# A transformer layer on eight cores: proj moved one block behind fc and into seven products, fc into seven products two blocks earlier

### What does this kernel compute?

```python
x = x + attn(layernorm(x), w_qkv, w_o)   # softmax over an axis of length 1: every weight is 1,
                                         # so attn is one row per sequence: (sum of rows) wv^T wo^T
xn = layernorm(x)
h = xn @ absmean(W_fc).T                 # [4096 rows, 1024] x [1024, 4096], weights in {-1, 0, 1}
h = gelu(h, approximate=False)
h = layernorm(h, ln_w, ln_b)             # over 4096
x = x + h @ absmean(W_proj).T            # [4096 rows, 4096] x [4096, 1024]
# absmean(W): sign(W) * min(round(|W| / (mean(|W|) + 1e-6)), 1)
```

### Which lines change?

- proj of block p runs between the fc matmuls of block p + 1 (of block 7: behind the last fc), in slots of eight matmuls of 512 columns. Block 0 is as before. Block 1 takes eight plain products of quarters, blocks 2 to 7 take seven.
- Left factors (high and low f16 parts, of sums of quarters of gelu(h) scaled by ln_w) are made by ScalarE and VectorE in buffers EF, stored to DRAM (`gfac`) and loaded back into a ring of four entries, together with their part of the right factors (`qfac`), which are stored there once. The 256 KB and 512 KB parts of an entry serve two slots.
- fc runs in seven products from block 2 on. Block 1's fc is plain and has no proj beside it. The sums of weights that seven products need are made beside proj 0, fc 1 and fc 2.
- Each finished product is added from PSUM straight into the rows of the output (`read`), with the signs that the right factors carry; before, a row group was read once.
- The second sequence's attention (row sums, weighting, products with wv and wo) moves from the proj of blocks 1 and 2 to the fc of blocks 1, 2 and 3.

```diff
-NF = 3
-LS = lambda b: 1024.0 if b <= NF else 256.0
-J_SUM = 12
+LS = lambda b: 1024.0 if b <= 1 else 256.0
+WS = 4.0
...
+    dgf = nc.dram_tensor("gfac", [2, 7, 4, 128, 2, 1024], F16, kind="Internal").ap()
+    dqf = nc.dram_tensor("qfac", [8, 4, 128, 2048], F8, kind="Internal").ap()
...
-        GG = at("GG", [128, 4 + NJ, 2, 256], F16, big)
-        QS = at("QS", [128, 3, 16, 512], F8, big + 36864)
+        QS = at("QS", [128, 3, 16, 512], F8, big)
+        C1 = [at(f"C1_{k}", [128, 2, 512], F32, big + 24576 + 8192 * k) for k in range(2)]
+        C2 = [at(f"C2_{k}", [128, 2, 512], F32, big + 28672 + 8192 * k) for k in range(2)]
+        SQ = at("SQ", [128, 2, 512], F32, big + 40960)
+        AR = at("AR", [128, D], F32, big + 57344)
+        RG = [at(f"RG{k}", [128, 2, 2, 2, 256], F16, big + 65536 + 6144 * k) for k in range(4)]
+        RQ = [at(f"RQ{k}", [128, 4, 512], F8, big + 69632 + 6144 * k) for k in range(4)]
...
+        PLAIN = [(0, 0, 0, True, None), (1, 1, 0, False, (0, 0)), (0, 3, 1, True, None), (1, 2, 1, False, (0, 1)),
+                 (3, 0, 0, True, None), (2, 1, 0, False, (1, 0)), (3, 3, 1, True, None), (2, 2, 1, False, (1, 1))]
+        SEVEN = [(0, 0, 0, True, (0, 0)), (1, 1, 1, True, (0, 0)), (6, 6, 0, False, (0, 1)), (4, 5, 1, True, (1, 1)),
+                 (3, 4, 0, False, (1, 1)), (5, 2, 1, False, (0, 1)), (2, 7, 0, False, (1, 0))]
+        products = lambda p: PLAIN if p == 1 else SEVEN
+        first_bank = lambda p: 0 if p == 1 else p % 2
+        done_before = lambda p: sum(len(products(i)) for i in range(1, p))
+        reads_before = lambda p, k=0: (sum(2 * sum(x[4] is not None for x in products(i)) for i in range(1, p))
+                                       + 2 * sum(x[4] is not None for x in products(p)[:k]))
+        entries_before = lambda p: sum(4 * len(products(i)) for i in range(1, p))
...
+        def slots_behind(b, c):
+            if b < 2:
+                return 0
+            start = 6 if b == 2 else 2 * entries_before(b - 1)
+            inner = 2 * entries_before(b) - 8 - start
+            return start + inner * (c + 1) // 56
...
+            def store_factor(n, k):
+                s, par = n % 8, (n // 8 + 1) % 2
+                first, count, step = {0: (0, 1, 1), 1: (1, 2, 1), 2: (3, 2, 1), 3: (5, 2, 1)}[k]
+                if n < 8 and k == 2:
+                    step = 3
+                    first = 0
+                sync.wait_ge(v_e[k], made_before(n, k) + 1)
+                if s == 0 and n >= 16 and k == 0:
+                    sync.wait_ge(p_rr, entries_before(n // 8))
+                sync.dma_start(out=dgf[par, first:first + (count - 1) * step + 1:step, s // 2, :, s % 2, :]
+                               .rearrange("x p e -> p x e"),
+                               in_=EF[k][:].rearrange("p x s i t -> p x (s i t)")).then_inc(d_ef[k], 16)
...
+            def load_entry(p, e):
+                k, q = (e - entries_before(p)) // 4, (e - entries_before(p)) % 4
+                f, w = products(p)[k][0:2]
+                if e == 0:
+                    sync.wait_ge(p_proj, 4)
+                    sync.wait_ge(*sums_stored(8, 0))
+                    sync.wait_ge(*sums_stored(8, 1))
+                    sync.wait_ge(d_qf, 256)
+                if e >= 4:
+                    sync.wait_ge(p_rr, e - 3)
+                pair = {0: 0, 1: 1, 2: 1, 3: 2, 4: 2, 5: 3, 6: 3}[f]
+                if p == 1 and f in (0, 3):
+                    pair = 2
+                sync.wait_ge(d_ef[pair], 16 * (made_before(8 * (p - 1) + 2 * q + 1, pair) + 1))
+                sync.dma_start(out=RG[e % 4][:].rearrange("p c s i t -> p (c s i t)"),
+                               in_=dgf[p % 2, f, q].rearrange("p c e -> p (c e)")).then_inc(d_rr[e % 4], 16)
+                sync.dma_start(out=RQ[e % 4][:].rearrange("p i d -> p (i d)"), in_=dqf[w, q]).then_inc(d_rr[e % 4], 16)
...
+            def store_sums(i):
+                gpsimd.wait_ge(v_ts, i + 1)
+                gpsimd.dma_start(out=dqf[4:8, i // 2, :, 1024 * (i % 2):1024 * (i % 2) + 1024].rearrange("k p e -> p k e"),
+                                 in_=sums_of_proj(i)[:].rearrange("p k i d -> p k (i d)")).then_inc(d_ts[ts_place(i)], 16)
+            def store_quarter(k, j0, d0):
+                for q in range(4):
+                    gpsimd.dma_start(out=dqf[k, q].rearrange("p (i d) -> p i d", i=4),
+                                     in_=QP[:, j0 + 4 * q:j0 + 4 * q + 4, d0:d0 + 512]).then_inc(d_qf, 16)
...
+            def hi(n, k):
+                if k == 0:
+                    scalar.wait_ge(a_w, 4 * (n - 8) + 2)
+                elif k == 1:
+                    scalar.wait_ge(a_w, 4 * (n - 8) + 4)
+                elif k == 2:
+                    scalar.wait_ge(v_m1, n - 7)
+                else:
+                    scalar.wait_ge(v_m2, n - 7)
+                if made_before(n, k):
+                    scalar.wait_ge(d_ef[k], 16 * made_before(n, k))
+                C = (C1 if k in (0, 2) else C2)[n % 2]
+                if k == 0:
+                    scalar.activation(out=EF[0][:, 0, 0, :, :], in_=C[:, :, 0:256], func=AF.Copy).then_inc(a_h, 1)
+                else:
+                    scalar.activation(out=EF[k][:, :, 0, :, :], in_=quarters(C[:]), func=AF.Copy).then_inc(a_h, 1)
...
+            for o in range(NJ):
+                n = o // 4
+                if o == 0:
+                    tensor.wait_ge(a_hi, 8)
+                    tensor.wait_ge(v_lo, 8)
+                    tensor.wait_ge(v_uvs, 1)
+                    tensor.wait_ge(v_pf, 3)
+                if n >= 1 and o % 4 == 0:
+                    tensor.wait_ge(a_g1, n)
+                if n >= 1 and o % 4 == 2:
+                    tensor.wait_ge(a_g21, n)
+                last = None
+                for d in range(8):
+                    for s in range(2):
+                        last = tensor.matmul(out=F[o % 4], lhsT=QF[:, tile_of(o), 128 * d:128 * d + 128],
+                                             rhs=LT[:, s, d, :],
+                                             start=(d == 0 and s == 0), stop=(d == 7 and s == 1))
+                last.then_inc(p_fc, 1)
...
+            def bank_is_free(p, k, g):
+                half = (first_bank(p) + products(p)[k][2]) % 2
+                if products(p)[k][3]:
+                    before = [i for i in range(k) if (first_bank(p) + products(p)[i][2]) % 2 == half]
+                    if before:
+                        tensor.wait_ge(v_r, reads_before(p, before[-1]) + g + 1)
+                    elif p > 1:
+                        before = [i for i, x in enumerate(products(p - 1)) if (first_bank(p - 1) + x[2]) % 2 == half]
+                        tensor.wait_ge(v_r, reads_before(p - 1, before[-1]) + g + 1)
+                    else:
+                        tensor.wait_ge(v_pf, 4)
+                    if not any((first_bank(p) + products(p)[i][2]) % 2 == half for i in range(k)) and products(p)[k][2] == 1:
+                        tensor.wait_ge(v_rc3, p + 1)
+                elif products(p)[k - 2 if p > 1 else k - 1][4] is not None:
+                    tensor.wait_ge(v_r, reads_before(p, k - 2 if p > 1 else k - 1) + g + 1)
+            def proj_slot():
+                e = slot[0] // 2
+                p = next(p for p in range(1, NB) if e < entries_before(p + 1))
+                k, q, g = (e - entries_before(p)) // 4, (e - entries_before(p)) % 4, slot[0] % 2
+                opens = products(p)[k][3]
+                if g == 0:
+                    tensor.wait_ge(d_rr[e % 4], 32 * (e // 4 + 1))
+                if q == 0:
+                    bank_is_free(p, k, g)
+                last = None
+                for c in range(2):
+                    for i in range(2):
+                        for t in range(2):
+                            last = tensor.matmul(out=bank_of(p, k, g), lhsT=RG[e % 4][:, c, t, i, 128 * g:128 * g + 128],
+                                                 rhs=RQ[e % 4][:, 2 * c + i, :],
+                                                 start=(opens and q == 0 and c == 0 and i == 0 and t == 0),
+                                                 stop=(q == 3 and c == 1 and i == 1 and t == 1),
+                                                 skip_group_check=True)
+                if g == 1:
+                    last.then_inc(p_rr, 1)
+                elif q == 3:
+                    last.then_inc(p_pr, 1)
+                slot[0] += 1
...
+            for b in range(2, NB):
+                d_bank, c_bank = FB[:, 0:512], FB[:, 512:1024]
+                a_of = lambda m: FB[:, 1024 + 512 * (m % 2):1536 + 512 * (m % 2)]
+                proj_until(slots_behind(b, -1))
                 for s in range(8):
-                    n = 8 * (b - NF - 1) + s
-                    a_bank = fcb(b)[:, 1024 + 512 * (n % 2):1536 + 512 * (n % 2)]
+                    n = 8 * (b - 1) + s
+                    m = n - 8
+                    f = 7 * (b - 2)
                     if s == 0:
```

(281 more changed lines are left out.)

1365 lines of the change are left out of this document (665 added, 700 removed).

### What did one profiled run look like?

The page is one execution under the profiler, slowest core; times in us unless marked ns, Lnnn a source line. Parts: engine busy times, 40 slices in busy tenths (PEclk is TensorE's granted clock), DMA queues, the critical chain, the costliest instruction groups (busy, mean ns, idle before and its releaser), DMA issues.

```text
span 1873.8 us, 27345 instructions; the slowest of 8 cores (1869.5 to 1873.8 us)
## 1 busy us (share of the span) xinstructions
PE 1801.6 (96%) x10138; PEld 993.3 (53%) x10138; DVE 1263.9 (67%) x1925; ACT 567.8 (30%) x738; POOL 34.0 (2%) x67
## 2 busy tenths in 40 slices
PE   7199999999999998999999999999999999999999
PEld 3144444444444444444445677467764777467764
DVE  5888846677678786368774777657774777645653
ACT  0379761133034321022230233313331233313320
POOL 0000000000000000000000000000000000000000
PEclk9589999999999999999999999999999999999999
DMA  9956695300542008400203001210113001110002
GB/s 295 338 176 180 184 292 154 113 1 1 155 160 91 1 8 234 141 12 23 68 1 113 24 23 57 79 68 1 46 46 112 24 24 57 34 68 1 1 1 79
DMA packets 54867, 163.35 MB, mean 87 GB/s; under 512 B 6224, under 2 KB 20688, under 8 KB 52816
## 3 DMA queue, kind: packets, MB, share of 16 engines
q1 hardware_dynamic: 45664, 128.57, 22.0%
q0 software_dynamic: 9072, 33.03, 5.0%
HBM read 130.12 MB, written 31.46 MB: 86 GB/s over the span
## 4 chain that ended last, share of the span: by engine, by line
PE 84%; DVE 5%; DMA 5%; DVEq 2%; issue 2%; ACT 2%; SPq 1%; ACTq 0%; POOLq 0%
PE FB L720 21%; PE FB L868 10%; PE PB L868 10%; PE PB L825 9%; PE PB L671 9%; PE FB L686 6%; PE PB L686 6%; PE FB L671 6%; PE PB L741 3%; PE FB L615 2%; DMA WF<-wf 2%; PE FB L741 1%; DMA XE<-x 1%; DMA XR<-wv 1%; DMA out<-XE 1%
## 5 line engine op out<-in xcount | busy, mean ns | idle before, releaser
L720 PE MATMUL FB<-LT,QF 128*128 128x512 f16 x2048 | 447.6, 379 | 0.4 <-DVE XE L1052 0.3
L720 PEld LDWEIGHTS FB<-LT,QF 128*128 128x128 fp8e4 x2048 | 200.2, 98 | 242.3 <-issue 1.3
L825 PE MATMUL PB<-QP,G 128*128 128x512 fp8e4 x1024 | 223.8, 381 | 1.4 <-DVE XE L1076 1.4
L479 ACT ACTIVATE GTQ<-FB 128x512 f32<-128x512 f32 x128 | 76.0, 594 | 356.6 <-PE FB L720 239.8
L671 PE MATMUL PB<-QP,GG 128*128 128x512 fp8e4 x768 | 178.0, 379 | 0.0
L686 PE MATMUL FB<-QP,GG 128*128 128x512 fp8e4 x768 | 166.8, 379 | 0.0
L825 PEld LDWEIGHTS PB<-QP,G 128*128 128x128 f16 x1024 | 100.5, 98 | 123.6 <-issue 4.7
L686 PEld LDWEIGHTS FB<-QP,GG 128*128 128x128 f16 x768 | 74.9, 98 | 89.5
L868 PE MATMUL PB<-LTW,QF 128*128 128x256 f16 x1024 | 117.5, 273 | 2.2 <-DVE C L1494 1.3
L671 PEld LDWEIGHTS PB<-QP,GG 128*128 128x128 f16 x768 | 75.1, 98 | 81.6
L671 PE MATMUL FB<-QP,GG 128*128 128x512 fp8e4 x512 | 117.7, 379 | 0.0
(11 more groups left out here) (228 smaller groups left out, 2137.2 us busy)
## 6 DMA issues: line engine op xcount, KB each, us to landing
XR<-wp SPq DMA_DIRECT2D x64, 512.0 KB, 5.7
XR<-x SPq DMA_DIRECT2D x48, 512.0 KB, 5.6
XE<-x POOLq DMA_DIRECT2D x32, 512.0 KB, 3.6
out<-XE POOLq DMA_DIRECT2D x31, 512.0 KB, 2.9
WF<-wf SPq DMA_DIRECT2D x15, 1024.0 KB, 32.0
blocks<-TR SPq DMA_DIRECT2D x28, 512.0 KB, 2.8
XR<-blocks SPq DMA_DIRECT2D x112, 128.0 KB, 3.0
XS<-x SPq DMA_DIRECT2D x12, 512.0 KB, 11.9
```

The lines of the kernel that those rows point to most:

```text
L479: scalar.activation(out=GT(c), in_=F[j % 4], func=AF.Gelu, scale=1.0 / LS(b)).then_inc(a_gelu, 1)
L720: last = tensor.matmul(out=F[j % 4], lhsT=QF[:, j, 128 * d:128 * d + 128], rhs=LT[:, s, d, :], start=(d == 0 and s == 0), stop=(d == 7 and ...
L825: last = tensor.matmul(out=P[tg % 2][:, 512 * hh:512 * hh + 512], lhsT=G[:, j, s, 128 * tg:128 * tg + 128], rhs=QP[:, j, 512 * hh:512 * hh ...
```

### How long did it take before?

| | us |
|---|---|
| median of 3 executions | 1879.23 |
| range | 1877.14 to 1941.74 |
| profiled execution, its span | 1873.8 |
| cores in it | 1869.5 to 1873.8 |
| PE busy | 1801.6 (96%) |
| PE weight loads busy | 993.3 (53%) |
| DVE busy | 1263.9 (67%) |
| ACT busy | 567.8 (30%) |
| DMA | 163.35 MB, mean 87 GB/s |

### Faster or slower?

The edit cost 8.6% of the run time.

| | before | after |
|---|---|---|
| median, us | 1879.88 | 2039.96 |
| range, us | 1877.14 to 1941.74 | 2038.07 to 2043.62 |
| span of the profiled execution | 1873.8 | 2042.1 |
| PE busy | 1801.6 (96%) | 1756.4 (86%) |
| DVE busy | 1263.9 (67%) | 1451.7 (71%) |

The kernel is slower: ratio after to before 1.0861, 95% interval 1.0845 to 1.0877. In some executions of every kernel here the cores of one die show a lower granted clock and the time is some per cent longer, as in the 1941.74; the ratios and the times of the experiments are those of the other executions. TensorE's busy time fell by 45.2 us and its idle time rose from 72.2 to 285.7, by 213.5: together the 168.3 us between the two spans.

A forecast was written before the change was run, and what follows sets the result against it. TensorE was taken to bound the kernel from the first fc on. 1879 us, minus 99 shed by TensorE, plus 34 of stalls, gave 1814, or 1808 if the backlogs overlap; range 1784 to 1846.

The forecast's parts named there:

- The saving: TensorE over the whole kernel: 84 us less from proj of six blocks, 15 from fc of blocks 2 and 3; 99 us.
- nearly all idle time before lay in the first 130 us: TensorE in the kernel before: nearly all its idle time lies in the first 130 us, which the change leaves alone.
- VectorE's sum: VectorE per block: additions about 14.7 us in each of eight steps, plus bank reads, residual rows, ln2 and factors; some 175 us.
- It fits: VectorE's 175 us fit in TensorE's 202 per block, but not in block 1, and barely in blocks 2 and 3.
- it fits too: DMA traffic of about 45 MB per block, 220 GB/s, fits, since the queues moved about 310 GB/s while busy.
- The way to the other side: Factor stores one step late in one ordered queue, TensorE waiting 12 us more per block: about 1890 us; slower had 0.06.
- 10 us of stall: Block 1, where fc stands alone (112 us) and VectorE has about 120 plus 13 for factors: 10 us of stall.
- 216 and 10 of stall: Block 2: VectorE about 205 us of TensorE's 216, with the second sequence's attention and last weight sums; 10 us of stall.
- 202 and 6: Block 3: VectorE about 195 us of TensorE's 202, with the second sequence's attention and last weight sums; 6 us of stall.

### Why was the prediction wrong?

The forecast was 1808 us and a gain; the kernel took 2040.

**Main cause.** At the end of each block TensorE runs dry. The change took away what hid the moves, the transposed rows of the next block that go out to DRAM and back before its fc can start: behind an fc stood 62 us of its own proj, now 10 us of the one before. At a later boundary TensorE waited twice for entries, 7.05 and 7.39 us, while SyncE stood 15.5 us behind the write of the last row group. With the moves left out the kernel took 1928 us in place of 2040, 112 of the 232 us between the forecast and the result, and a later block fell from 223 to 203 us at the same 213 GB/s. Putting the moves on a queue of their own gave 27 of these 112; what remains is the round trip itself, which the next fc's factors wait for, and the moves' own share of the traffic.

**The saving was nearly right.** I said TensorE sheds 99 us. With the moves out, half of each entry loaded, the sums on 32 columns and the last entries loaded first, the kernel took 1863 us, and the same 10522 matmuls were busy 1712.7 us, 89 less than before, at a clock of still only 0.963, and 195.7 us in a later block, where I had 202. That nearly all idle time before lay in the first 130 us was said too strongly: it was 55.3 of 72.2 us.

**VectorE's sum was right as an average.** Forecast: 175 us of work in a block; VectorE was busy 166.8 us in a later block of 223. "It fits" held on average, not by step: TensorE's waits for the results that VectorE adds up came to 35 us, with ScalarE's to 64, and narrowing its sums to 32 columns gained 49 us.

**Traffic was checked by the wrong measure.** Forecast: 45 MB and 220 GB/s per block, against 310 while busy, hence no stall. 212 GB/s it was. But a mean rate says nothing of how long one transfer takes in a burst: at the boundary the engines were full and the write of one 512 KB tile took 15.5 us, where the median before was 2.8. This is the step that failed most: "it fits too" priced DMA by bytes where the path had latency, and my sum held no term for the boundary.

**The way to the other side was seen, in the wrong place and too small.** I had named SyncE's ordered queue and late factor stores, at 12 us a block and 1890 us. The queue did run late, by waiting for a move's write rather than for a factor; entries cost 108.9 us of waiting, and the moves together 20 us for each later block.

**The clock was left out.** A pause also costs what the lower clock behind it costs: the changed kernel's matmuls were busy 1756.4 us at a mean granted clock of 0.937, those of the 1863 us kernel, without pauses in its later blocks, 1712.7 at 0.963, so 44 us of the loss are matmuls on a lower clock.

**Blocks 1 to 3 were under-priced.** For fc 1 (the fc of block 1) I allowed 10 us of stall. It lasted from 360.7 to 501 us, 140 where 112 are needed, and the first entry behind it came 17.1 us late. VectorE was busy 104.9 us of these 140, less than the 120 that I had, so its work alone does not explain the stall. The trace shows two waits that my sum did not have: VectorE stood 22.2 us for ScalarE's half of a factor, and ScalarE stood 23.5 us for the rows of the second sequence's attention (`AR<-x`), which the change had moved beside fc 1 and which have one buffer, so that each row is loaded only when the one before is summed. No run took these loads out. With VectorE's sums on 32 columns fc 1 took 132 us. Block 2 took 265 us from its first fc product to block 3's (532.8 to 797.8), where I had 216 and 10 of stall, and block 3 took 259, where I had 202 and 6. With the moves out they took 239 and 243 us, and with the other costs off as well 221 and 231: block 2's excess was these costs, and of block 3's 51 us, 23 were left. The trace of that last kernel has 14.9 us of them in front of the attention's own matmuls in block 3, where TensorE waits for VectorE; this is a reading, and no run tested it.

Not settled: how the 85 us between the moves on their own queue and no moves at all divide into latency and traffic (their bytes are 25 of 434 MB; halving the entries, 77 MB, gave 58 us, so by that slope about 19 are traffic, an estimate), and why the last proj starts 14 us late: loading its first entries ahead of the last stores gained nothing (2045 us), as the pause moved behind them, but that order also held the stores back. The gains of the single changes overlap (219 us added up, 177 together), and of the 232 us missed 55 are left with all of them made.

### What carries over to other kernels?

When stages are shifted against each other, list what each boundary still hides: every round trip that used to end under a long stage must now end under the short piece left there. Price a transfer on such a path by its landing time under the new traffic, not by mean bytes per second, and add what TensorE's clock costs behind each pause. A queue that waits in order for a write should not also feed the engine that bounds the kernel, but freeing the queue pays in full only if the data behind the wait are not needed at the same moment: here it gave 27 us of 112.

### What did the runs show of the hardware?

The write of a 512 KB tile to DRAM kept its queue waiting 15.5 us in a full stretch (DMA share 0.98 over these 16 us) and 10.65 us on GpSimd's queue; the median from issue to landing was 7.4 us in the changed kernel, at a mean of 213 GB/s, against 2.8 us before, at 87 GB/s. At a boundary the granted clock fell to 0.58 after a pause of 7 us, and 16 matmuls took 5.64 us in place of 3.62. With the moves left out, a later block moved 213 GB/s with a DMA share of 0.71 and no wait for an entry at all, so here the same rate did no harm where nothing waited for a single landing.
